# A transformer layer on eight cores: two stores of the out-projection stage are issued by ScalarE instead of SyncE

## The diff under test

The engine that issues two DMA stores in `c1_tail` is changed; what they wait for and the semaphores they raise stay the same.

```diff
-                t_x1st[j] = P.do("sync", lambda s, j=j, jp=jp: s.dma_start(
+                t_x1st[j] = P.do("scalar", lambda s, j=j, jp=jp: s.dma_start(
                     out=x1_h[j * 128:(j + 1) * 128, :], in_=x1b[:, jp, :]),
                     after=[t_x1[j]], sem="x1s%d" % jp, n=16)
...
-                t_q8st[j] = P.do("sync", lambda s, j=j, jp=jp: s.dma_start(
+                t_q8st[j] = P.do("scalar", lambda s, j=j, jp=jp: s.dma_start(
                     out=q8_h[j * 128:(j + 1) * 128, :], in_=qnat[:, jp, :]),
                     after=[t_qn], sem="q8%d" % jp, n=16)
```

## What the kernel has to compute

```python
x = x + layernorm(attention(layernorm(x)))       # causal, 16 heads of 128, with Wq, Wk, Wv, Wo and biases
x = x + layernorm(ffn(layernorm(x)))

def ffn(x):                                      # weight int8 (2048 x 2048)
    scale = max(abs(x), axis=-1) / 127           # one per token
    q = clip(round(x / scale), -128, 127)
    return ((q @ weight.T) * scale * w_scale + bias).astype(float16)
```

## Baseline

| what | us |
|---|---|
| time, median of 3 runs (lowest to highest) | 3990.04 (3988.51 to 3992.53) |
| profiled execution: its own time | 3988.77 |
| profiled execution: span of the slowest core (of all cores) | 3987.2 (3970.9 to 3987.2) |
| TensorE matmuls busy, whole span | 2622.7 (66%) |
| VectorE busy, whole span | 1104.1 (28%) |
| ScalarE busy, whole span | 1097.0 (28%) |
| 128 bias matmuls of the heads (L694), busy | 96.6 |
| 1024 other matmuls of the heads (L702), busy | 260.7 |

### One profiled run, no edit

The page is one execution under the profiler, slowest core; times in us unless marked ns, Lnnn a source line. Parts: engine busy times, 40 slices in busy tenths (PEclk is TensorE's granted clock), DMA queues, the critical chain, the costliest instruction groups (busy, mean ns, idle before and its releaser), DMA issues.

```text
span 3987.2 us, 33753 instructions; the slowest of 8 cores (3970.9 to 3987.2 us)
## 1 busy us (share of the span) xinstructions
PE 2622.7 (66%) x11368; PEld 1140.8 (29%) x11368; DVE 1104.1 (28%) x1897; ACT 1097.0 (28%) x1714; POOL 152.3 (4%) x44
## 2 busy tenths in 40 slices
PE   0000029999787778987778987778957888435644
PEld 0000014444333333433333433333422333112221
DVE  0006201111033322233322233322233555402212
ACT  0004100000045433445433445433441222101111
POOL 0000000000000000000000000000000000013323
PEclk9999999999888889988888988888977777668777
DMA  9998871000200011100011100011024333443232
GB/s 126 134 178 299 218 141 42 38 37 37 69 19 14 21 27 27 27 21 13 21 27 27 27 21 14 20 27 27 6 66 140 107 126 112 126 89 92 88 85 95
DMA packets 351211, 282.25 MB, mean 71 GB/s; under 512 B 321090, under 2 KB 321090, under 8 KB 337474
## 3 DMA queue, kind: packets, MB, share of 16 engines
q1 hardware_dynamic: 207172, 187.81, 15.4%
q0 software_dynamic: 3072, 41.94, 7.8%
q10 hardware_dynamic: 140800, 50.35, 5.3%
HBM read 191.92 MB, written 117.44 MB: 78 GB/s over the span
## 4 chain that ended last, share of the span: by engine, by line
PE 52%; DVE 11%; ACT 9%; ACTq 7%; another core or an unknown queue 7%; DMA 4%; issue 4%; POOL 4%; SPq 2%; DVEq 0%; POOLq 0%
PE ps_b L362 11%; PE ps_v L264 11%; PE ps_b L380 7%; PE ps_b L523 6%; PE ps_b L528 6%; PE ps_b L481 6%; ACTq L803 4%; PE ps_c L702 3%; ACT P_sb L492 3%; DVE bn6b L638 2%; DVE t L410 2%; ACTq L220 2%; ACT kT L370 2%; POOL att L845 2%
## 5 line engine op out<-in xcount | busy, mean ns | idle before, releaser
L492 ACT ACTIVATE P_sb<-ps_b,negb 128x512 bf16<-128x512 f32 (+3 forms) x1280 | 687.7, 644 | 106.2 <-PE ps_b L481 104.7
L523 PE MATMUL ps_b<-P_sb,v_sb 128*128 128x512 bf16 (+3 forms) x1280 | 458.7, 359 | 64.7 <-DVE P_sb L500 50.7
L264 PE MATMUL ps_v<-wv_all,xT 128*128 128x512 bf16 x2048 | 444.9, 381 | 46.3 <-DMA wv_all<-wv_r 46.3
L362 PE MATMUL ps_b<-xT,wkh 128*128 128x512 bf16 x2048 | 447.1, 380 | 23.3 <-DMA wkh<-wk_bf 23.2
L528 PE MATMUL ps_b<-P_sb,ones_sq 128*128 128x512 bf16 (+3 forms) x1280 | 453.6, 359 | 0.0
L481 PE MATMUL ps_b<-qT,kT 128*128 128x512 bf16 (+3 forms) x1280 | 429.6, 364 | 6.6 <-DVE negb L456 6.6
L824 PE MATMUL ps_c<-big,qTj 128*128 128x512 bf16 x1024 | 239.6, 399 | 283.1 <-DMA qTj<-q_h 283.1
L236 PE MATMUL ps_v<-bv_sb,ones_f 1*128 1x512 f32 x8 | 7.2, 1072 | 526.3 <-DMA xT<-xln_h 526.3
L380 PE MATMUL ps_b<-xT,wqh 128*128 128x512 bf16 x1024 | 259.2, 421 | 81.2 <-ACT kT L370 81.2
L264 PEld LDWEIGHTS ps_v<-wv_all,xT 128*128 128x128 bf16 x2048 | 201.0, 98 | 291.3 <-issue 51.5
L362 PEld LDWEIGHTS ps_b<-xT,wkh 128*128 128x128 bf16 x2048 | 199.9, 98 | 264.0 <-issue 27.5
(11 more groups left out here) (75 smaller groups left out, 1641.7 us busy)
## 6 DMA issues: line engine op xcount, KB each, us to landing
xin<-x_seq SPq DMA_DIRECT2D x48, 1024.0 KB, 7.5
xln_h<-xlnb ACTq DMA_DIRECT2D x32, 512.0 KB, 8.0
v_nat<-vout SPq DMA_DIRECT2D x32, 512.0 KB, 2.6
v_sb<-v_nat SPq DMA_DIRECT2D x512, 32.0 KB, 1.8
x_h<-x1b SPq DMA_DIRECT2D x16, 1024.0 KB, 3.9
x1c<-x_h SPq DMA_DIRECT2D x16, 1024.0 KB, 7.4
out<-att SPq DMA_DIRECT2D x16, 1024.0 KB, 4.7
wq_bf<-wq_r POOLq DMA_DIRECT2D x1, 8192.0 KB, 88.4
```

The costliest lines, as they stand in the source:

```text
L264: tmm = P.do("tensor", lambda t, par=par, kc=kc, ncc=ncc, st=st: t.matmul(ps_v[:, par * 4 + ncc, :], xT[:, kc, st * 128:(st + 1) * 128], w ...
L362: tmm = P.do("tensor", lambda t, par=par, kc=kc, nc8=nc8: t.matmul(ps_b[:, nc8, :], wkh[:, par, kc, :], xT[:, kc, nc8 * 512:(nc8 + 1) * 51 ...
L492: t_e = P.do("scalar", lambda sc, i2=i2, qoff=qoff: sc.activation(P_sb[:, i2, qoff:512], ps_b[:, i2, qoff:512], AF.Exp, bias=negb[:, :], s ...
L523: P.do("tensor", lambda t, par=par, kt=kt, qcp=qcp, qoff=qoff, first=first, is_last=is_last, i2=i2: t.matmul(ps_b[:, 4 + qcp, qoff:512], v ...
```

## Measured

The edit saved 0.96% of the run time.

The kernel takes 3954.33 us with the change; the kernel before, on the same chip, takes 3991.31 (medians of all runs). Some executions of either kernel show a lower granted clock on one die and take longer; without them, as in all that follows, the medians are 3952.65 and 3991.18 us, some 38 us apart, with a ratio of 0.9904 (95% interval 0.9894 to 0.9915).

The account below looks back on a forecast made before the run. The prediction took the serial chain of sixteen out-projection tails, every second one held up by a late yTj load, as the bound: 3990.0 - 39.1 = 3951 us, range 3944 to 3962.

Parts of the forecast that it names:

- TensorE keeps ahead and the tails run back to back: Out-projection stage: a head's 64 matmuls take 16.21 us, bias some 6, an unhindered tail 24.17, so tails never wait for TensorE.
- needs only the matmuls two heads before it: yTj load on SyncE's queue: for head j+1 it waits only for head j-1's matmuls, a whole tail earlier.
- ScalarE would issue the stores for nothing: Tails on ScalarE: issues of about a third of a microsecond fit in its wait before each Sqrt, about 7.7 us.
- The rival of the prediction: Tails on ScalarE: 32 issues delay Sqrt 1.5 us each, adding 48 us against 39 saved, 3999 us; chance of slower 0.03.
- the 39.1 us of VectorE's waits: Out-projection tails: VectorE's seven waits for late matmuls inside the stage, 100.1 - 61.0 = 39.1 us, all to be saved.
- the transposes and the FFN behind the stage only start earlier: After the out-projection stage: nothing else is removed, and the transposes and FFN merely start earlier; no size of their own.

## Looking back

### Why the prediction was right

The stage works on 16 blocks of 128 tokens; each has a head (TensorE's matmuls) and a tail (the chain of VectorE and ScalarE steps from LayerNorm to quantisation). The main cause of the gain of some 38 us: in the kernel before, the load of a later head's attention output (yTj) stood in SyncE's in-order queue behind the store of the quantised rows, which waits for the end of a tail. TensorE got its data so late that VectorE, which carries the serial tail chain, waited for it seven times, about 5 us each: 39.1 us on core 7, 35.8 us on the average of the cores. Only every second tail was held up, as the delay of one gave the next head time: head 3's matmuls followed head 2's at once and ended at 3106.29 us, before tail 2 ended at 3109.75. Taking that one store off SyncE's queue alone gave 3948.9 and 3954.6 us, against 3991.4 before. Taking the other store, of the residual sum, off alone gave 3990.7. Leaving both on SyncE and placing the load ahead of them gave 3950.5 and 3952.8; and with both stores on ScalarE but the load made to wait as long as before, the kernel took 3993.4. So an early load was enough for the gain and needed for it, and which engine issues the stores did not matter.

Point by point:

- The step that, with the load early, TensorE keeps ahead and the tails run back to back was right. After the change VectorE waits for the stage's matmuls once, at its start (61.3 us), where it had waited eight times (100.1 us, of which 61.0 at the start), and the last tails come every 24.17 us, as an unhindered pair had in the trace before.
- The step that the load, with the stores gone from its queue, needs only the matmuls two heads before it was not quite so. From head 5 on it stood behind another load, that of the residual rows, which waits for the residual sum of a tail: for head 6 the rows were issued at 3112.55 us and the load at 3113.00, though the matmuls had ended at 3107.94. The prediction did not look at this load. It cost nothing here, as TensorE never waited for yTj inside the stage.
- That ScalarE would issue the stores for nothing was right. The 32 issues took 0.33 to 0.37 us each, and ScalarE then still idled until VectorE's variance came; its idle time before Sqrt fell from 239.7 to 199.9 us over 31 times, about as much as the tails gained, and was still some 6.4 us each. The rival of the prediction (a Sqrt made 1.5 us late by each of the 32 issues, 3999 us) is out.
- The term that was mis-sized, by little, is the 39.1 us of VectorE's waits, taken from one core, core 7, the slowest in both traces. That is the most of the eight: 100.1 - 61.0 on core 7, but 34.6 on core 1, 36.0 on core 3 and 35.0 on core 5 by the same reading, and 35.8 on average. From the first tail's LayerNorm step to the last one's, the cores gained 36.8 us on average (399.7 to 363.0), close to the measured 38; 3990 - 36.8 would have given 3953. On core 7 the landing of the seven yTj loads on the chain took 23.0 us, against 20.3 on core 1: 2.7 of the 4.5 us between these two.
- The step that the transposes and the FFN behind the stage only start earlier held within their scatter. On core 7 the stretch from the first transpose of w8 to the first FFN matmul grew from 68.1 to 74.6 us and took back 6.5 us of the 40.1 gained. Over the eight cores that stretch is 68.1 to 73.7 us before (mean 70.6) and 70.5 to 74.6 after (mean 72.0), and it is 69.1 to 74.2 (mean 72.0) in the run with only the store of the residual sum moved, which gained nothing. So core 7's 6.5 us can't be put down to the change; whether the 1.4 us of the means is due to anything was not tested.

The Trainium skill says on "DMA: Bandwidth & Descriptors", section "Issuing engines are not separate DMA queues", that DMAs of several issuing engines share the same 16 DMA engines, and that spreading them saves only the issue time on the sequencer. The trace agrees about the sharing: the yTj load took 7.2 us to land (median) after the change and 3.3 before, the store of the residual sum 8.0 and 3.9, now that they and the load of the residual rows leave within half a microsecond of each other (3112.55 to 3113.00 us). With both stores left on SyncE and the load placed ahead the kernel is as fast. By that rule alone (0.33 + 0.34 us of issue per tail, 16 tails) the change was worth some 11 us, an estimate, if all of it had been on the path; the measured 38 us lie in the wait that an issue carries with it.

### What to carry to other kernels

The program order of one engine's DMA issues is a dependency that no semaphore shows; here it cost some 38 us. For each load, look at what the transfer issued just ahead of it waits for. A load that is needed soon belongs ahead of a store that waits for the end of a long chain, or on another engine's queue; moving only the store with the latest wait, or only the load's place in the order, was enough here. Then look again at what the load stands behind in the new order. Size such a wait on all cores, not only on the slowest of one execution, and check that the engine which takes over the issue idles at that place anyway.

### What the runs showed that was not expected

The eight bias matmuls with which a head begins took between 3.67 and 7.16 us in these two traces, with the clock that TensorE was granted. After an idle of 10.91 us before the change they took 7.16 us, at a granted clock of 0.50 from 3062 to 3069 us (1.2 GHz); after the change those that followed other matmuls without a break at 3050 us took 3.69 us, at 1.00 (2.4 GHz). The idle just before them does not settle it alone: one of 2.16 us was followed by 7.16 us at 0.50, a longer one of 3.25 us by 5.32 us. The timeline of TensorE before, and then after:

```profile
3061.93 7.16 PE L694 MATMUL ps_c<-bo_sb,ones_f 1*128 1x512 f32 x8 [10.91 <-DMA yTj<-yt_hb]
```

```profile
3050.21 3.69 PE L694 MATMUL ps_c<-bo_sb,ones_f 1*128 1x512 f32 x8
...
3110.09 7.16 PE L694 MATMUL ps_c<-bo_sb,ones_f 1*128 1x512 f32 x8 [2.16 <-ACT wrk L715]
...
3207.11 5.32 PE L694 MATMUL ps_c<-bo_sb,ones_f 1*128 1x512 f32 x8 [3.25 <-ACT wrk L715]
```

It costs nothing in the stage after the change, where TensorE waits for the tails. Before, the seven late heads all began with bias matmuls of 7.16 us at 0.50, on the path. At 3.69 us each they would have ended 3.47 us sooner, an estimated 24 of the 39.1 us of VectorE's waits on core 7: the late load cost its own lateness and, by this estimate, the slow clock behind the idle it caused. No run separates the two.
